# Graph attention kernel: ScalarE fetches 8 single rows a group in place of 5, unevenly spread over each pair of groups

### Which function is being tuned?

```python
w_ij = silu(edge_feats @ rad_W1 + rad_b1) @ rad_W2 + rad_b2
w_ij = w_ij + (silu(chi_scalar @ sph_W1 + sph_b1) @ sph_W2 + sph_b2)
q_i = (node_feats @ Wq)[receivers]                 # as (edges, 8, 16)
k_j = (node_feats @ Wk)[senders]
alpha = (q_i * w_ij * k_j).sum(axis=-1) / sqrt(16) * cutoffs[:, None]
v_j = (node_feats @ Wv)[senders]
out = segment_sum(alpha[..., None] * v_j, receivers) / 16
x = layernorm(x + out)
```

### Which lines change?

ScalarE's rate `RA` goes from 5 rows a group to 8, so 25 of its tiles are fetched in this way instead of 15; with SyncE's 21 that makes 46. The rows of a pair of groups are split unevenly: after the SiLUs of the even group come 4, after those of the odd group 12. The register load of every fourth group takes 32 row numbers in place of 20.

```diff
-RS, RA = 7, 5
+RS, RA = 7, 8
...
+            def act_rows_upto(g):
+                return RA * g - (RA // 2 if g % 2 else 0)
+
             def act_rows(g):
                 if g % 4 == 0:
                     act.load(act_row, rowsA[g // 4:g // 4 + 1, :])
-                for r in range(RA * g, RA * (g + 1)):
+                for r in range(act_rows_upto(g), act_rows_upto(g + 1)):
                     u, p = r // 128, r % 128
```

### What did one profiled run look like?

One profiled execution on the slowest core, in us unless ns is written; L12 is line 12 of the kernel. 1 busy time (PEld: TensorE's weight loads), 2 busy tenths in 40 slices (PEclk: granted clock), 3 DMA queues, 4 the chain that ended last, 5 costly groups with the idle time before them and its releaser, 6 DMA issues. The chain is left out here.

```text
span 2049.5 us, 53167 instructions
## 1 busy us (share of the span) xinstructions
PE 1864.7 (91%) x13595; PEld 1498.8 (73%) x13595; DVE 1401.1 (68%) x3387; ACT 554.1 (27%) x943; POOL 1498.7 (73%) x1585
## 2 busy tenths in 40 slices
PE   6699999998989999999998999989899998999987
PEld 6487777777777777777777777777677777777766
DVE  4488676776667666677676766767667666667765
ACT  4323222222222222222222222222222222222223
POOL 2777777777777777777777777777777777777772
PEclk9799999989898888798888979889989888989997
DMA  9865666565555655655556555566555655655543
GB/s 329 243 166 168 168 169 169 168 169 152 165 167 150 168 168 150 167 150 168 158 158 168 153 164 165 152 167 167 151 167 151 168 164 153 168 150 167 166 117 102
DMA packets 192212, 339.60 MB, mean 166 GB/s; under 512 B 79956, under 2 KB 104516, under 8 KB 191908
## 3 DMA queue, kind: packets, MB, share of 16 engines
q0 software_dynamic: 75648, 206.67, 36.3%
q1 hardware_dynamic: 111688, 126.33, 21.2%
q10 hardware_dynamic: 4572, 3.19, 0.6%
HBM read 321.08 MB, written 14.95 MB: 164 GB/s over the span
## 5 line engine op out<-in xcount | busy, mean ns | idle before, releaser
L451 POOL DMA_INDIRECT kvt<-kvtab,srcS x1576 | 1497.6, 950 | 516.3 <-issue 505.1
L519 ACT ACTIVATE hs<-bank,B 128x512 f32<-128x512 f32 x806 | 508.6, 683 | 1429.8 <-PE bank L463 1096.8
L598 DVE TENSOR_TENSOR t<-bank,kvt 128x512 f32<-128x512 f32 (+1 forms) x403 | 273.3, 678 | 536.2 <-DMA kvt<-kvtab,srcS 331.0
L497 PEld LDWEIGHTS bank<-oh,msg 128*128 128x128 f32 x3224 | 438.8, 211 | 197.4 <-issue 154.6
L486 PE MATMUL bank<-W2r,hs 128*128 128x128 f32 x3224 | 515.3, 309 | 2.7 <-ACT hs L519 2.7
L497 PE MATMUL bank<-oh,msg 128*128 128x32 f32 x3224 | 474.6, 294 | 19.7 <-DVE accT L558 19.6
L486 PE MATMUL bank<-W2s,hs 128*128 128x128 f32 x3224 | 473.7, 295 | 0.0
L486 PEld LDWEIGHTS bank<-W2r,hs 128*128 128x128 f32 x3224 | 445.0, 214 | 5.8 <-ACT hs L519 4.2
L486 PEld LDWEIGHTS bank<-W2s,hs 128*128 128x128 f32 x3224 | 441.9, 212 | 0.0
L606 DVE TENSOR_REDUCE bank<-t 128x32 f32<-128x512 f32 x403 | 279.9, 695 | 13.9
L622 DVE TENSOR_TENSOR msg<-kvt,bank 128x512 f32<-128x512 f32 (+1 forms) x403 | 272.0, 675 | 13.8
(11 more groups left out here) (66 smaller groups left out, 228.7 us busy)
## 6 DMA issues: line engine op xcount, KB each, us to landing
eft<-in_ef SPq DMA_DIRECT2D x101, 512.0 KB, 4.6
kvS<-kvtab SPq DMA_DIRECT2D x2688, 1.0 KB
dbt<-dst SPq DMA_DIRECT2D x101, 384.0 KB
kvA<-kvtab ACTq DMA_DIRECT2D x1920, 1.0 KB
kvt<-kvtab,srcS POOLq DMA_INDIRECT x1576
qwt<-qtab SPq DMA_DIRECT2D x403, 24.0 KB
kvtab<-kvt SPq DMA_DIRECT2D x24, 256.0 KB, 4.1
qtab<-qx SPq DMA_DIRECT2D x12, 384.0 KB, 4.9
```

What stands on the lines that cost most here:

```text
L451: pool.indirect_dma_start(kvt[:, g % KS, t, :], None, kvtab, bass.IndirectOffsetOnAxis(ap=srcS[:, g * TG + t:g * TG + t + 1], axis=0),).th ...
L497: m = pe.matmul(SB[:, 0:W], msg[:, g % MS, t, :], oh[:, g % MS, t, :], start=(t == 0), stop=(t == TG - 1))
L519: act.activation(hs[:, g % HS, j, :], HB[i % 4][:, :], ACT.Silu, bias=B1[:, j:j + 1]).then_inc(m_si, 1)
L598: m = dve.tensor_tensor(t1[:, s, a:b, :], tiles(WB[s][:, :])[:, a:b, :], kv[:, :, 0:D], ALU.mult)
```

### How fast was the old version?

| | |
|---|---|
| median of 3 runs | 2053.52 us (2052.7 to 2053.67) |
| the profiled execution: its own time | 2050.79 us |
| its span | 2049.5 us |
| mean granted TensorE clock | 0.887 |
| busy, TensorE matmuls | 1864.7 us (91%) |
| busy, VectorE | 1401.1 us (68%) |
| busy, ScalarE | 554.1 us (27%) |
| busy, Pool | 1498.7 us (73%) |
| gathers by Pool | 1576 |
| single rows by SyncE and by ScalarE | 2688 and 1920 |

### What was expected?

The prediction took Pool's unbroken gathers, 1.255 us from start to start, to set the end. From 2053.5 us it took 12.6 us for ten gathers and added 0.4 us for pieces and jitter: 2041.3 us, range 2038 to 2048 us.

### Did it help?

Change in run time: -0.64%.

The changed kernel takes 2040.24 us (median of 8 runs, 2037.87 to 2040.95), the kernel before, timed beside it, 2053.14 us (8 runs, 2051.51 to 2054.01). The ratio is 0.9936, with a 95% interval of 0.9925 to 0.9947: 12.9 us less, and the whole interval lies on the faster side.

The account below looks back on a forecast made before the run.

Parts of the forecast that it names:

- Pool sets the pace: Pool's 1576 gathers run without a break, 1.255 us from start to start; nobody holds Pool up, VectorE waits 331.0 us for gathers.
- Ten gathers are 12.6 us: Ten gathers taken off Pool, no work added to it: 10 x 1.255 = 12.6 us off the path setting the end.
- Twenty more pieces on VectorE and jitter, 0.4 us: Ten tiles split two VectorE instructions each, 20 short pieces more, absorbed by slack; 0.4 us kept for them and jitter.
- ScalarE has room for the rows: On ScalarE, a pair takes 9 us with a register load, about 7.5 without, against 9.8 us at Pool's pace.
- A SiLU late by 1 us is covered: A ScalarE SiLU 1 us late costs nothing, because the product reading it comes a round of TensorE later.
- TensorE is the tighter neighbour: TensorE is 91% busy at a mean clock of 0.887, but the rate asked of it rises by only 0.6%.
- strongest way to the other side: ScalarE's twelve-row burst delays SiLUs; VectorE's wait moves to TensorE, growing 50 ns a group: 2061 us; slower by over 0.2%: 0.06.

### Why was the prediction right?

It forecast 2041.3 us, and 2040.24 us was measured. That the two lie 1.1 us apart is closer than the runs can tell; the mechanism is what they show. **The main cause is Pool's count of gathers: ten fewer, at 1.255 us each.** With the ten gathers made again beside the fetched rows the kernel took 2050.56 us (ratio to before 0.9995), and with ten gathers left out of the kernel before, and no row more for ScalarE, 2041.1 us (ratio 0.9944, against 0.9936 for the change).

- **Pool sets the pace.** Right. Its gathers follow one another without a break in every trace, 1.255 to 1.258 us from start to start, although it is "73% busy": between two gathers lie 0.30 to 0.33 us in all six traces, never more, and these aren't counted as busy. The price holds for far more than ten: with sixty further gathers left out the time fell to 1962.47 us, 1.28 us for each of the 70.
- **Ten gathers are 12.6 us.** Right. 12.9 us was measured, with 10.9 to 15.4 us by the interval of the ratio; the kernels with and without the ten gathers, both with 8 rows a group, differ by 12.1 us by their ratios to the kernel before. The single pair of traces shows only 9.8 us in span, because single executions differ by about 2 us.
- **Twenty more pieces on VectorE and jitter, 0.4 us.** Not to be told from zero. A split tile's two pieces take 555 + 280 ns on average in place of 691, 0.144 us more, twice for each tile: 2.9 us of work in all for the ten, which are lost in the 389.7 us that VectorE waits for gathers.
- **ScalarE has room for the rows.** Right, and the sizes were close. From the first SiLU of a pair to the second group's it was 4.16 us, where the prediction let the 3.85 us of before stay about the same: one row fewer gave back 0.4 us, the longer register load took 0.7. The twelve rows took 4.6 us where 5 was said, a pair with the load 8.95 us (said: 9), one without 6.5 us (said: 7.5).
- **A SiLU late by 1 us is covered.** Right, with more room than that. With 8 rows behind every group, the second group's SiLU came another 1.6 us later, 5.77 us behind the first one's, and the kernel took 2039.8 us, no more than with 4 and 12. TensorE waited for the SiLUs' output once in the whole of the changed kernel, for 4.2 us at the start of the loop, as before, and as with 8 rows behind every group.
- **TensorE is the tighter neighbour.** Not shown, and not needed. A busy share of 91% looked close to full. But with sixty further gathers left out it did the same work in 4% less time at 92% busy, while VectorE's wait for it stayed near 150 us. The prediction's strongest way to the other side, VectorE's wait moving from the gathers to TensorE, didn't occur: its wait for TensorE's second layer was 202.7 us before and 141.2 us after. Nor did the gain come from TensorE's clock, higher after (0.902 against 0.887 in the profiles): with ten gathers left out and 5 rows a group the gain came at 0.891 to 0.895, and with the 8 rows and all gathers made there was none at 0.896 to 0.912.

SyncE and ScalarE pay about 0.4 us of issue for one row (seven in 2.79 us on SyncE, ten in 3.81 us on ScalarE), some 50 us for a tile of 128, where Pool pays 1.255 us for the same tile. It is a poor exchange in engine time, and a good one here because ScalarE's time was idle and Pool's was not. The Trainium skill, page "DMA: Bandwidth & Descriptors", section "Issuing engines are not separate DMA queues", says that starting DMAs on several engines saves only the sequencer's time to start them, usually small beside the transfer. The traces agree with the first half: both kernels moved the same data, 339.6 and 339.9 MB, with the 16 DMA engines busy 59% of the time in both, and what was saved was Pool's time to start ten gathers. To the second half, "usually small", this kernel is an exception: that starting time, 1.255 us a gather, was the bound, and so the whole gain.

### What carries over to other kernels?

Read an engine that issues transfers by its spacing from start to start, first to last, and not by its busy share: a queue that is 73% busy may have no gap at all. If the consumers wait for it in sum much longer than the change could save (331 us against 12.6 here), the forecast is a plain product of count and spacing. The sum is a sign and no fixed reserve: with the change it rose to 389.7 us, while VectorE waited less for TensorE. Before arranging extra work around the instructions of an engine, ask who waits for their results; here hardly anybody did, and the simplest spread did as well.

### What did the runs show of the hardware?

- The register load grows with its count. From a pair's first SiLU to its first row it was 1.68 us with 20 row numbers (997.88 to 999.56) and 2.40 us with 32 (994.12 to 996.52): 0.72 us for 12 registers, 0.06 us each. At other places of the two traces it was 1.64 to 1.69 and 2.36 to 2.69 us.
- Rows issued back to back by ScalarE cost 0.40 us each: (3.81 - 0.23) / 9 us for a run of ten, of which 0.23 us is the DMA instruction itself. 1280 more of them beside Pool's gathers left the pace of these at 1.2548 us.
- TensorE's mean granted clock went with ScalarE's rows more than with the time. With 5 rows a group it was 0.883 to 0.900 in thirteen runs of the kernel before and 0.891 to 0.895 with ten gathers left out (2041.1 us). With 8 rows it was 0.902 to 0.916 in ten runs of the changed kernel, 0.905 to 0.914 with the even spread, and 0.896 to 0.912 with all gathers made (2050.56 us). VectorE's waits moved the same way: from 331.0 us for gathers and 202.7 for TensorE's second layer with 5 rows to 389.7 and 141.2 with 8, and 373.1 and 153.7 with 8 and all gathers made. Why, no run shows. With sixty gathers left out TensorE did the same work in 4% less time at 0.914 to 0.921, so the shorter pauses between its groups didn't cost clock.
